# Mixer weights loaded and prepared in the normalisation block

## The edit

The mixer's weight tiles become a class that is built ahead of the normalisation block. The normalisation block issues their 14 loads and the first four band loads behind that of x, and GpSimd forms the tap product (in place, where it had read the taps from a tile of the mixer) and the copy of the beta weights there. The mixer's block keeps the three clears, the gates, the scaling of the output weights and its waits on the two semaphores.

```diff
@@ -81,7 +81,38 @@
         newton_step(nc, eng, k, x, y, t, sem, before)
 
 
-def normalise_input(nc, x_d, stateT, ident):
+class MixerWeights:
+
+    def __init__(self, nc, stack, stage):
+        def sb(name, shape):
+            return stack.enter_context(nc.sbuf_tensor(name, shape, F32))
+
+        self.wproj = sb("d_wproj", [P, 3, P])
+        self.wtap = sb("d_wtap", [P, 3, CONV, P])
+        self.wb = sb("d_wb", [P, H])
+        self.wbx = sb("d_wbx", [P, H, D])
+        self.filt = sb("d_filt", [P, SHORT + LONG])
+        band_own = sb("d_band", [P, 2 * BAND_CH * SPAN])
+        self.band = [(band_own[:, :] if i == BAND_SLOTS - 1 else stage[:, i * 2 * BAND_CH * SPAN:(i + 1) * 2 * BAND_CH * SPAN])
+                     .rearrange("p (j c t) -> p j c t", j=2, c=BAND_CH) for i in range(BAND_SLOTS)]
...
+        self.below = sb("d_below", [P, C])
+        self.upto = sb("d_upto", [P, C])
+        self.loaded, self.prepared = nc.alloc_semaphore("m_loaded"), nc.alloc_semaphore("m_prepared")
+        self.band_in = [nc.alloc_semaphore(f"m_band_in{i}") for i in range(BAND_SLOTS)]
+
+
+NLOAD = 14
+
+
+def normalise_input(nc, x_d, stateT, ident, m, w):
 
     with ExitStack() as stack:
         def sb(name, shape, dt=F32):
...
@@ -105,6 +136,25 @@
         @block.sync
         def _(sp):
             sp.dma_start(xt[:, :, :], x_d.rearrange("b (u p) d -> p (b u) d", p=P)).then_inc(s_in, 16)
+            loads = ((m.wproj[:, :, :], w["wproj"]), (m.wtap[:, :, :, :].rearrange("p a k c -> p (a k c)"),
+                                                      w["taps"].to_broadcast([P, 3 * CONV * P])),
+                     (m.wb[:, :], w["wb"]), (m.filt[:, :], w["filt"]), (m.heads[:, :], w["heads"]),
+                     (m.w1a[:, :], w["w1"][0:P, :]), (m.w1b[:, :], w["w1"][P:2 * P, :]), (m.b1[:, :], w["b1"]),
+                     (m.w2x[:, :, :], w["w2x"]), (m.b2x[:, :], w["b2x"]),
+                     (m.normw[:, :], w["normw"]), (m.wout[:, :], w["wout"]),
+                     (m.below[:, :], w["below"]), (m.upto[:, :], w["upto"]))
+            for dst, src in loads:
+                sp.dma_start(dst, src).then_inc(m.loaded, 16)
+            assert len(loads) == NLOAD
+            for i in range(BAND_SLOTS):
+                sp.dma_start(m.band[i], w["band"][i].rearrange("p (j c t) -> p j c t", j=2, c=BAND_CH)).then_inc(m.band_in[i], 16)
+
+        @block.gpsimd
+        def _(pool):
+            pool.wait_ge(m.loaded, 16 * NLOAD)
+            nc.gpsimd.tensor_tensor(m.wtap[:, :, :, :], m.wtap[:, :, :, :],
+                                    m.wproj[:, :, :].unsqueeze(2).to_broadcast([P, 3, CONV, P]), ALU.mult).then_inc(m.prepared, 1)
+            nc.gpsimd.tensor_copy(m.wbx[:, :, :], m.wb[:, :].unsqueeze(2).to_broadcast([P, H, D])).then_inc(m.prepared, 1)
 
         @block.vector
         def _(dve):
...
@@ -159,25 +209,10 @@
             return stack.enter_context(nc.sbuf_tensor(name, shape, dt))
 
 
-        wproj = sb("d_wproj", [P, 3, P])
-        wtap = sb("d_wtap", [P, 3, CONV, P])
-        wb = sb("d_wb", [P, H])
-        wbx = sb("d_wbx", [P, H, D])
-        filt = sb("d_filt", [P, SHORT + LONG])
-        band_own = sb("d_band", [P, 2 * BAND_CH * SPAN])
-        band = [(band_own[:, :] if i == BAND_SLOTS - 1 else stage[:, i * 2 * BAND_CH * SPAN:(i + 1) * 2 * BAND_CH * SPAN])
-                .rearrange("p (j c t) -> p j c t", j=2, c=BAND_CH) for i in range(BAND_SLOTS)]
-        heads = sb("d_heads", [P, 6])
+        wtap, wbx, filt, band, heads = m.wtap, m.wbx, m.filt, m.band, m.heads
+        w1a, w1b, b1, w2x, b2x = m.w1a, m.w1b, m.b1, m.w2x, m.b2x
+        normw, wout, below, upto = m.normw, m.wout, m.below, m.upto
         hv = sb("d_hv", [P, 8])
-        w1a = sb("d_w1a", [P, 2 * P])
-        w1b = sb("d_w1b", [P, 2 * P])
-        b1 = sb("d_b1", [P, 2])
-        w2x = sb("d_w2x", [P, 2, P])
-        b2x = sb("d_b2x", [P, 1])
-        normw = sb("d_normw", [P, 1])
-        wout = sb("d_wout", [P, P])
-        below = sb("d_below", [P, C])
-        upto = sb("d_upto", [P, C])
 
         qc = sb("d_qc", [P, GT])
         kc = sb("d_kc", [P, GT])
...
@@ -205,7 +240,6 @@
         str4 = sb("d_str4", [P, 4, NB, D])
         cen = sb("d_cen", [P, 4 * NB, D])
 
-        taps = cen[:, 0:3 * CONV * P // D, :].rearrange("p b d -> p (b d)").rearrange("p (a k c) -> p a k c", a=3, k=CONV)
         ssum = sb("d_ssum", [P, 4, NB])
         svar = sb("d_svar", [P, 4, NB])
         smsq = sb("d_smsq", [P, 4, NB])
...
@@ -244,27 +278,13 @@
                 group(g, g == NG - 1)
 
         block = stack.enter_context(nc.Block())
-        NLOAD = 14
 
         @block.sync
         def _(sp):
-            loads = ((wproj[:, :, :], w["wproj"]), (cen[:, 0:3 * CONV * P // D, :].rearrange("p b d -> p (b d)"),
-                                                    w["taps"].to_broadcast([P, 3 * CONV * P])),
-                     (wb[:, :], w["wb"]), (filt[:, :], w["filt"]), (heads[:, :], w["heads"]),
-                     (w1a[:, :], w["w1"][0:P, :]), (w1b[:, :], w["w1"][P:2 * P, :]), (b1[:, :], w["b1"]),
-                     (w2x[:, :, :], w["w2x"]), (b2x[:, :], w["b2x"]),
-                     (normw[:, :], w["normw"]), (wout[:, :], w["wout"]),
-                     (below[:, :], w["below"]), (upto[:, :], w["upto"]))
-            for dst, src in loads:
-                sp.dma_start(dst, src).then_inc(S["loaded"], 16)
-            assert len(loads) == NLOAD
-            for i in range(BAND_SLOTS):
-                sp.dma_start(band[i], w["band"][i].rearrange("p (j c t) -> p j c t", j=2, c=BAND_CH)).then_inc(S[f"band_in{i % BAND_SLOTS}"], 16)
-
             def later_bands():
                 for i in range(BAND_SLOTS, NBAND):
                     sp.wait_ge(S["band_mm"], i - BAND_SLOTS + 1)
-                    sp.dma_start(band[i % BAND_SLOTS], w["band"][i].rearrange("p (j c t) -> p j c t", j=2, c=BAND_CH)).then_inc(S[f"band_in{i % BAND_SLOTS}"], 16)
+                    sp.dma_start(band[i % BAND_SLOTS], w["band"][i].rearrange("p (j c t) -> p j c t", j=2, c=BAND_CH)).then_inc(m.band_in[i % BAND_SLOTS], 16)
 
             for g in range(NG):
 
...
@@ -285,13 +305,9 @@
 
         @block.gpsimd
         def _(pool):
-            pool.wait_ge(S["loaded"], 16 * NLOAD)
             nc.gpsimd.memset(vpad[:, :, :], 0.0).then_inc(S["vpad_zero"], 1)
             nc.gpsimd.memset(stat[:, :, :], 0.0).then_inc(S["vpad_zero"], 1)
             nc.gpsimd.memset(vc[:, :, 0:SPAN], 0.0).then_inc(S["vpad_zero"], 1)
-            nc.gpsimd.tensor_tensor(wtap[:, :, :, :], taps, wproj[:, :, :].unsqueeze(2).to_broadcast([P, 3, CONV, P]),
-                                    ALU.mult).then_inc(S["prep"], 1)
-            nc.gpsimd.tensor_copy(wbx[:, :, :], wb[:, :].unsqueeze(2).to_broadcast([P, H, D])).then_inc(S["prep"], 1)
             for g in range(NG):
 
                 pool.wait_ge(S["beta"], g + 1)
...
@@ -303,7 +319,7 @@
 
         @block.scalar
         def _(act):
-            act.wait_ge(S["loaded"], 16 * NLOAD)
+            act.wait_ge(m.loaded, 16 * NLOAD)
             act.wait_ge(S["vpad_zero"], 3)
 
             nc.scalar.activation(hv[:, 0:1], heads[:, 0:1], ACT.Sigmoid).then_inc(S["hv_act"], 1)
...
@@ -344,7 +360,6 @@
             def tokens_out(u):
 
                 act.wait_ge(S["v_first_turned"], u + 1)
-                act.wait_ge(S["prep"], 1)
                 for half in range(2):
                     nc.scalar.activation(vtok[half][:, :, 4 * u:4 * u + 4],
                                          ps[:, 4 + u % 2, :].rearrange("p (n c) -> p c n", n=4)[:, half * SPAN:(half + 1) * SPAN, :],
...
@@ -720,9 +735,9 @@
 
         @block.tensor
         def _(pe):
-            pe.wait_ge(S["prep"], 2)
+            pe.wait_ge(m.prepared, 2)
             pe.wait_ge(S["wout"], 1)
-            pe.wait_ge(S["loaded"], 16 * NLOAD)
+            pe.wait_ge(m.loaded, 16 * NLOAD)
             T = nc.tensor
 
             def blocks(bank, lhs, rhs, sem):
...
@@ -1922,8 +1937,10 @@
                 nc.gpsimd.affine_select(out=ident[:, :], in_=ident[:, :], compare_op=ALU.not_equal, fill=1.0,
                                         base=0, pattern=[[-1, P]], channel_multiplier=1).then_inc(s_id, 1)
                 pool.wait_ge(s_id, 2)
-    normalise_input(nc, a["x"], stateT, ident)
-    delta_mixer(nc, a["x"], stateT, ident, a, base_d, stage, s_wqkv, s_base)
+    with ExitStack() as stack:
+        m = MixerWeights(nc, stack, stage)
+        normalise_input(nc, a["x"], stateT, ident, m, a)
+        delta_mixer(nc, a["x"], stateT, ident, m, a, base_d, stage, s_wqkv, s_base)
     local_transformer(nc, stateT, ident, stage, s_wqkv, s_base, a["wqkv"], a["scales"], a["wb_all"], a["par"], a["rot"], a["mask"], v_d, base_d, out_d)
 
 
```

More of the change, by code:

```diff
@@ L81, in newton_rsqrt @@
         newton_step(nc, eng, k, x, y, t, sem, before)
-def normalise_input(nc, x_d, stateT, ident):
+class MixerWeights:
[10 more added lines that the diff above has]
```

(19 more changed lines are left out.)

## What the kernel has to compute

```python
xn = _layernorm(x, axis=-1)                 # (x - mean) / sqrt(var + 1e-5)
x = x + _L0_attn_ref(xn, ...) + _L0_ffn_ref(xn, ...)

def _L0_attn_ref(hidden_states, ...):
    q = jax.nn.silu(causal_dwconv(hidden_states @ Wq, conv_q))    # 4 taps; k and v in the same way
    ...
    beta = jax.nn.sigmoid(hidden_states @ Wb)
    o_delta, _ = delta_rule(qh, kh, vh, beta, lam)
    short, long = fir_conv(v_direct, fir_short_w), fir_conv(v_direct, fir_long_w)    # 3 and 63 taps
    p = fusion_gate(hidden_states, short, long, delta, v_direct, ...)
    o = p[..., 0:1] * short + p[..., 1:2] * long + p[..., 2:3] * delta + p[..., 3:4] * v_direct
    return rms_norm(o, norm_w).reshape(B, L, H * DV) @ Wo

def _L0_ffn_ref(x, ...):
    for i in range(DEPTH):                  # 6 layers
        x = attn_layer(shift_tokens(x), ...) + x
        x = ffn_layer(shift_tokens(x), ...) + x
    return x
```

## Where the time went without the edit

| what | value |
|---|---|
| time, median of 3 runs | 3971.73 us (3968.78 to 3972.18) |
| the profiled execution's own time | 3966.87 us |
| its span | 3965.1 us |
| its mean granted TensorE clock | 0.951 of full speed |
| TensorE matmul busy | 3589.4 us (91%) |
| VectorE busy | 3022.7 us (76%) |
| ScalarE busy | 2842.0 us (72%) |
| GpSimd busy | 2308.3 us (58%) |

### Profiler output for the unedited kernel

How to read it: one execution, slowest core, us unless ns; L and a number is a source line. 1 busy time by engine, 2 the same in 40 slices (tenths; PEclk the granted TensorE clock), 3 DMA queues, 4 the chain that set the end, 5 groups by cost and what they waited for, 6 DMA issues and landing times.

```text
span 3965.1 us, 140581 instructions
## 1 busy us (share of the span) xinstructions
PE 3589.4 (91%) x58802; PEld 2946.9 (74%) x58802; DVE 3022.7 (76%) x5808; ACT 2842.0 (72%) x5375; POOL 2308.3 (58%) x2139
## 2 busy tenths in 40 slices
PE   4755645999999999999999999999999999999998
PEld 3634433788878888878888888888788887888886
DVE  4577767877787777887777877777877778877774
ACT  2322214888888888888888888888888888878886
POOL 1000004767666667766677666776667766666762
PEclk9777756999999999999999999999999999999999
DMA  2000002433333333344333333333333333343332
GB/s 63 24 30 12 2 13 63 114 93 88 90 88 105 105 89 88 94 105 111 91 87 88 94 100 105 90 92 93 105 106 89 88 94 93 95 108 98 102 98 55
DMA packets 149461, 331.94 MB, mean 84 GB/s; under 512 B 17632, under 2 KB 27616, under 8 KB 147168
## 3 DMA queue, kind: packets, MB, share of 16 engines
q1 hardware_dynamic: 148832, 322.93, 30.7%
HBM read 218.01 MB, written 104.86 MB: 81 GB/s over the span
## 4 chain that ended last, share of the span: by engine, by line
PE 67%; DVE 7%; ACT 6%; issue 4%; POOL 0%; DVEq 0%; ACTq 0%; POOLq 0%
PE bank L1670 19%; PE bank L1729 9%; PE bank L1787 8%; PE bank L1760 7%; PE bank L1707 7%; PE bank L1744 4%; PE bank L1837 3%; PE bank L1775 3%; ACT L1328 3%; PE bank L1828 3%; DVE rot_a L1470 2%; DVE rot_b L1477 2%; DVE ss L1485 2%; ACT pT L1262 1%; ACT gate L1328 1%
## 5 line engine op out<-in xcount | busy, mean ns | idle before, releaser
L1131 POOL TENSOR_TENSOR qk<-rot_a,rot_b 128x512 f32<-128x512 f32 x768 | 985.8, 1284 | 763.0 <-PE bank L1707 746.4
L1141 POOL TENSOR_TENSOR qk<-qk,rn 128x512 f32<-128x512 f32 x768 | 798.9, 1046 | 144.2 <-DVE rn L1549 144.2
L1470 DVE TENSOR_TENSOR rot_a<-bank,rot 128x512 f32<-128x512 f32 x768 | 528.9, 689 | 265.3 <-PE bank L1670 256.9
L1213 ACT ACTIVATE sq<-bank 128x512 f32<-128x512 f32 x768 | 461.5, 601 | 223.1 <-DVE rot_b L1477 165.8
L1670 PE MATMUL bank<-w_hi,xs_hi 128*128 128x512 f32 x1152 | 583.1, 506 | 35.4 <-POOL xs_lo L1121 18.2
L1485 DVE TENSOR_REDUCE ss<-sq 128x8 f32<-128x512 f32 x768 | 515.6, 671 | 46.3 <-ACT sq L1213 46.1
L1477 DVE TENSOR_TENSOR rot_b<-bank,rot 128x512 f32<-128x512 f32 x768 | 522.1, 680 | 0.0
L1707 PE MATMUL bank<-ident,qk 128*128 128x128 f32 x3072 | 471.1, 276 | 4.7 <-ACT qT L1224 1.9
L1670 PE MATMUL bank<-w_lo,xs_hi 128*128 128x512 f32 x1152 | 458.2, 398 | 0.0
L1670 PE MATMUL bank<-w_hi,xs_lo 128*128 128x512 f32 x1152 | 456.6, 396 | 0.0
L1729 PEld LDWEIGHTS bank<-kT,qT 64*32 64x32 f32 x24576 | 359.9, 107 | 121.1 <-issue 120.9
(11 more groups left out here) (235 smaller groups left out, 6843.8 us busy)
## 6 DMA issues: line engine op xcount, KB each, us to landing
vw<-value_scratch SPq DMA_DIRECT2D x576, 256.0 KB, 4.9
value_scratch<-v SPq DMA_DIRECT2D x192, 512.0 KB, 2.7
vw<-value_scratch SPq DMA_DIRECT2D x192, 192.0 KB, 3.7
stage<-in_wqkv SPq DMA_DIRECT2D x6, 1536.0 KB, 9.3
stage<-in_wb_all SPq DMA_DIRECT2D x6, 1088.0 KB, 9.1
stage<-in_band SPq DMA_DIRECT2D x6, 512.0 KB, 4.9
d_xt<-in_x SPq DMA_DIRECT2D x4, 512.0 KB, 4.6
base_scratch<-d_res SPq DMA_DIRECT2D x4, 512.0 KB, 3.1
```

The costliest lines, as they stand in the source:

```text
L1131: nc.gpsimd.tensor_tensor(qk[:, c, :], rot_a[:, c % 2, :], rot_b[:, c % 2, :], ALU.add)\
L1141: nc.gpsimd.tensor_tensor(y, y, rn[:, x.q, 8 * c:8 * c + 8].unsqueeze(2).to_broadcast([P, 8, DH]), ALU.mult).then_inc(S["scaled"], 1)
L1213: nc.scalar.activation(sq[:, :], proj_bank(x, c)[:, :], ACT.Square).then_inc(S["squared"], 1)
L1470: nc.vector.tensor_tensor(rot_a[:, c % 2, :].rearrange("p (h d) -> p h d", h=8), proj_bank(x, c)[:, :].rearrange("p (h d) -> p h d", h=8), ...
```

## Expected

The prediction took the kernel as TensorE-bound in the transformer layers, with a serial start where the change acts: 3971.7 - 8.1 = 3963.6, with a little for the clock 3963.3 us; 8 times in 10 within 3959.0 to 3967.5.

## Measured

The kernel needs nearly the same time, 0.2% less.

The changed kernel took 3962.93 us (median of 14 runs, 3959.50 to 3970.21) beside 3971.87 us for the kernel before (median of 14 runs, 3968.78 to 3974.20): 8.94 us or 0.23% less. The ratio is 0.998, 95% interval 0.9972 to 0.9987, so the gain lies between 5.2 and 11.1 us. The execution that was profiled took 3962.34 us itself, with a span of 3960.4 us.

The account below looks back on a forecast made before the run.

Parts of the forecast that it names:

- the clears would begin with the block: At the mixer's start, GpSimd's three clears no longer wait for the loads and start near 44.0 us, 7.9 us earlier.
- 49.54 was forecast: TensorE's first projection in the mixer waits for VectorE's scaling of the output weights, about 8.1 us earlier than 57.65.
- the rest of the kernel would move by as much: Behind TensorE's first projection, everything was to move by the same amount as its start, about 8.1 us.
- nothing behind depends on the moved loads: Reason given for the rest of the kernel moving along: nothing behind TensorE's start depends on the moved loads; no separate size.
- the clock would fall all the same in the shorter idle stretch: Before the first projection, TensorE's idle stretch shrinks to some 6 us and its clock was still expected to fall.
- a clock which stayed up: Case at the first projection: TensorE's clock does not fall in the idle stretch, winning some 3 us more.
- the little that the forecast added for the clock: Small clock gain at the mixer's start, taking the likeliest time from 3963.6 to 3963.3 us.
- x would not be held up by the weights behind it: In the normalisation, the loads should not delay x, which is issued first; no delay was counted.
- The rival that would have made the kernel slower: In the normalisation, x shares engines with 3,528 KB, landing up to 18 us later: 3982 us; slower had chance 0.03.
- The order that the forecast named: The queue delivers in order: 2 KB of wb, issued after 768 KB of taps, had taken 3.8 us.
- the move of the product at nothing for the normalisation: The tap product leaves GpSimd's part of the mixer's starting path; the prediction named no cost for the normalisation.

## Looking back

### Why the prediction was right

The main cause: TensorE's first projection in the mixer stood behind a wait for 14 weight loads that were issued only once the normalisation was over. With the loads issued behind that of x, TensorE began at 49.77 us instead of 57.65, 7.88 us earlier, and the kernel took 8.94 us less (3962.93 beside 3971.87, interval 5.2 to 11.1 us). With the loads alone moved, and the product left in the mixer, it took 8.43 us less; with the product alone moved, and eleven of the loads left in the mixer, it took 0.93 us more, which its interval does not tell from no change.

The forecast was 3963.3 us, within 3959.0 to 3967.5. That it lies within 0.4 us of the median is partly luck: single runs of the changed kernel lie between 3959.50 and 3970.21, and the interval of the gain leaves open whether it is above or below 0.2% (7.9 us). Step by step:

- That the clears would begin with the block, near 44.0 us: they began at 44.11. The path behind them kept its length, and TensorE started at 49.77 where 49.54 was forecast, released by VectorE's scaling of the output weights as forecast.
- That the rest of the kernel would move by as much: shown, as far as the intervals reach, by putting the start back. With fourteen extra clears on GpSimd ahead of the gates in the changed kernel, TensorE's start went to 63.77 us and the time to 4.70 us above the kernel before; against the changed kernel on the same chip the start was 14.25 us later and the time 13.5 us longer. A delay of half that size, which put the start at 57.23 us, left the time 3.0 us under the kernel before instead of 0.4; its interval, 5.6 us less to 1.2 more, holds both. The reason given, that nothing behind depends on the moved loads, passed over the four bands of the long convolution, which moved too; they had 70 us to spare in the kernel before (landed by 58.0 us, first used at 127.79).
- That the clock would fall all the same in the shorter idle stretch: it did. It was 0.51 in 45 to 49 us and 0.50 in 49 to 53, and at full in 57 to 61. These are the half and the full level. ScalarE's first read of a projection came 6.45 us after TensorE's start, and 6.79 us before the change: not the 3 us that, by the forecast's estimate, a clock which stayed up would have given. Nor does the 0.3 us between the two bear out the little that the forecast added for the clock: the same stretch took 6.04 us in a kernel that moved only the tiles' places, behind an idle stretch of 14.63 us, and 5.70 us behind one of 20.68 us, in the kernel with fourteen clears.
- That x would not be held up by the weights behind it: it landed 9.9 us after its issue, 10.3 us before the change. The rival that would have made the kernel slower, with x sharing the engines with the 3,528 KB behind it and landing up to 18 us later, did not occur. The order that the forecast named held: x landed at 11.9 us, the projection weights at 12.4, the taps at 14.5. But something that it had not named may have spared x as well: the second issue kept the queue for 5.34 us, so until 8.29 us only 192 KB had been issued behind x. No run separates the two.
- What the prediction did not see: it put the move of the product at nothing for the normalisation, without a reason. In the changed kernel it cost nothing, because the product came up while VectorE was in a long subtraction, and GpSimd was the one to wait: the product took 6.94 us instead of 3.42, with 19 us to spare. With the product moved and only the three loads that it needs issued early, it came up 2.6 us sooner, VectorE's 0.18 us scaling of the mean then took 1.64 us, and the normalisation ended some 1.3 us later. That the change lost nothing there was luck: it lay in the product's waiting for all fourteen loads, and not in a step that had been argued.

The 1.1 us by which the measured gain exceeds the start's shift is inside the interval. The three measurements with the loads early and no delay (the changed kernel twice, and the loads alone) lie 0.5 to 1.1 us under the shift of their start, and the changed kernel with seven or fourteen extra clears 2.6 and 1.4 us; the two kernels with loads late (the product alone moved, the tiles' places alone) lie 1.3 and 0.2 us above. A small further gain is possible, as from transfers that no longer run beside the mixer's first matmuls. No run here isolates it, and the first read of a projection does not show it (5.88 and 6.04 us behind TensorE's start in these two, 6.14 to 6.45 in the three), so it stays open.

### What to carry to other kernels

When an engine's first work in a stage is released by a load, and an earlier stage leaves the queue idle, issue the load there, behind that stage's own input; the gain is the shift of the first busy instruction of the engine that sets the end, read as the difference of two starts, down to the next releaser. Preparation work that runs beside other work of the same start buys next to nothing by being moved: with the loads alone moved, the product and the copy, still in the mixer, ended 0.15 us behind the scaling of the output weights that TensorE waited for anyway. For a gain of 0.2%, do not take it from the spans of two profiled executions: here they differed by 4.7 us where the medians differed by 8.9.

### What the runs showed of the hardware

GpSimd's product excluded two kinds of VectorE's instructions, a subtraction of two tiles and a scaling, and whichever came first held the other up until it ended; the recorded duration of the one held up contains the wait. In the changed kernel VectorE's subtraction of two tiles ran from 16.62 to 21.04 us; the product, recorded from 17.40, ended at 24.34, 3.30 us behind it, about its undisturbed 3.42. With the product alone moved, the product ran from 14.77 to 18.19 us undisturbed and VectorE's scaling of a 128x32 tile, recorded from 16.59, ended at 18.23. VectorE's reduction over 128x4096, which ran beside the product in that run from 14.77 to 16.55 us, took its usual 4.42 us. The Trainium skill, page SBUF — State Buffer, section "Who interferes with whom", says that VectorE and GpSimd share one pair of ports that is locked for a whole instruction, that a VectorE instruction with two inputs in SBUF contends with a GpSimd one that reads SBUF, that a scaling by a scalar can also contend, under conditions on its operands, that on Trainium2 a reduction never does, and that the order of issue decides who waits. By that rule, the trace agrees in all three cases.

The second transfer of the changed kernel kept its issuing queue for 5.34 us (2.90 to 8.24) while the transfer of x was under way, and for 5.53 us in the run with the product alone moved; the same issue took 0.37 us in the kernel before, where nothing was under way, and the issues that followed took 0.43 us each:

```profile
43.86 0.37 SPq L259 DMA_DIRECT2D d_wproj<-in_wproj  x1
```

With three loads to wait for, the product came up at 14.77 us, beside the reduction and ahead of the scaling; with fourteen, the last of them issued at 13.98 us, it came up at 17.40, beside the subtraction.

The time of one and the same kernel scattered by several microseconds (9 runs of the changed kernel from 3957.9 to 3970.92), and the two profiled executions show where at least part of it arises: in the mixer, where TensorE stops and starts often, the same 8048 matmuls ran at a mean granted clock of 0.71 in 569 us and of 0.69 in 574 us. In a kernel that moved only the tiles' places, whose median is that of the kernel before within its interval, the profiled execution took 577 us for them, at 0.70.
